# A graph kernel's rows gathered by hand: 16 groups to a loop body, three buffers, five hand tiles in pass one

## The chip, the cores and the metric

The kernel runs on one core of a Trainium2 chip. The metric is the device time of one execution in microseconds (us), lower is better. A core has five engines with queues of their own: PE (TensorE, matmul), DVE (VectorE), ACT (ScalarE), POOL (GpSimd) and SP (SyncE). Each of SP, ACT and POOL can issue DMAs.

## The reference

400,000 edges, sorted by their target node, join 12,500 nodes of 128 float32 features. Two layers follow each other:

```python
hr = einsum('ni,rio->rno', x, weight)                     # 3 relations
h = segment_sum(hr[edge_type, src] * edge_weight, dst)    # pass one
x = layernorm(x + relu(h))
msg = silu(concat(x[src], x[dst], edge_attr) @ W1 + b1) @ W2 + b2   # pass two
agg = segment_sum(msg, dst) / max(count, 1)
upd = layernorm_affine(gate * x + (1 - gate) * tanh(concat(x, agg) @ Wt + bt))
out = layernorm(x + upd)      # gate = sigmoid(concat(x, agg) @ Wg + bg)
```

## The kernel before

Five phases run one after the other, each a block of the five engines' programs with a barrier behind it:

1. `phase_tables` computes the table `hr` (three rows of 512 bytes per node) into DRAM, and on DVE the smallest and largest target block of every group (`extremes`, then `ranges`).
2. `phase_relational` is pass one.
3. `phase_nodes` does the first layernorm and writes the table `hs` of pass two.
4. `phase_messages` is pass two.
5. `phase_update` does the gate, tanh and the last two layernorms.

Both passes go through the edges in 391 groups of 1024. A group is 8 tiles of 128 edges, and each tile's 128 source rows have to be gathered from the table into a buffer `G` with one edge per partition. `in_bodies` writes `STEPS` = 8 groups out as a loop body and runs it 48 times; the last 7 groups stand behind the loop. The steps of a body carry the number `s`, the loop the number `i`, and `g` counts groups.

POOL gathers: one `indirect_dma_start` per tile of 128 rows (L358 in pass one, L790 in pass two). `G` is a ring of `RING` = 4 groups. In pass one POOL waits before group g until DVE has finished step g-3 (`step_done`, which a drain at the end of DVE's step counts); in pass two until DVE has added group g-4 into `pre` (`h_added`).

The last `BY_HAND` = 2 tiles of step 7 are not gathered by POOL. Their 256 rows are fetched "by hand": `by_row` loads some row offsets into registers of SP or ACT (one load per call) and then issues one DMA of 512 bytes per row (L106). SP's queue fetches one tile and ACT's the other, into one buffer `GH` (`mGH` in pass two). The buffer comes free once per body (`hand_free`), and its consumer is step 7. In pass one SP runs through its 128 rows in calls of 16 as soon as the buffer is free, and ACT does 64 rows at step 0 and 64 at step 4, each time behind a wait until DVE has finished that step. In pass two the rows are spread: SP takes 28, 28, 24, 24, 24 at its steps 3 to 7, ACT takes 20 behind the silu of step 7 and then 16, 16, 16, 16, 16, 16 and 12 behind those of steps 0 to 6.

The row offsets of the hand tiles are computed at the head of pass one. DVE does three operations over 12,544 numbers that lie in one partition (L461, L464, L465), SP and ACT wait for them, and SP stores one half for pass two.

Per group, pass one builds one-hot matrices on DVE (L427, L431), multiplies them with the gathered rows on PE (L509), and adds the result to `HU` on DVE (`back`, L440). A group whose edges cross from one block of 128 target nodes into others repeats that for each of them. Pass two is alike, with matmuls for the edge and the target part, an addition of the gathered rows on DVE (L968 for hand tiles, L969 for the others) and a silu on ACT (L852).

Of the kernel before, what the change touches and what calls it, by code (L numbers as in the profile page):

```python
# [27 lines left out]
P = 128  # L28
# [4 lines left out]
NREL = 3  # L33
# [5 lines left out]
STEPS = 8  # L39
BY_HAND = 2  # L40
SP_SHARES = (28, 28, 24, 24, 24)
ACT_SHARES = (20, 16, 16, 16, 16, 16, 16, 12)
# [6 lines left out]
HALVES = -(-GROUPS // HALF)  # L49
EPAD = GROUPS * GE  # L50
# [28 lines left out]
def by_hand(i, s):  # L79

    return s == STEPS - 1 and i is not BODIES


def tiles_of(i, s):

    if by_hand(i, s):
        return GROUP - BY_HAND
    return LAST_TILES if is_last(i, s) else GROUP


def landed(i, s):


    per_body = STEPS // RING * GROUP - (BY_HAND if s % RING == RING - 1 else 0)
    return 16 * (per_body * i + GROUP * (s // RING) + tiles_of(i, s))
# [20 lines left out]
class Build:  # L116


    def __init__(self, nc, stack):
        self.nc, self.stack = nc, stack  # L120
# [4 lines left out]
    def sem(self, name):  # L125
        return self.stack.enter_context(self.nc.semaphore(name))
# [12 lines left out]
def phase_tables(nc, keep, xT, w0, dst_tiles, hr):  # L139
# [4 lines left out]
    with ExitStack() as stack:  # L144
# [4 lines left out]
        dst_i = b.sb("dst_i", [P, TILES], I32)  # L149
        ext = b.sb("ext", [P, 2, GROUPS])  # L150
# [11 lines left out]
        dst_loaded = b.sem("dst_loaded")  # L162
        xT_loaded = [b.sem(f"xT_loaded{i}") for i in range(2)]
# [8 lines left out]
        passed = keep["passed"]  # L172
        block = stack.enter_context(nc.Block())

        @block.sync
        def _(sp):
            sp.dma_start(w0_sb[:, :], w0).then_inc(w0_loaded, 16)
            with sp.Fori(0, CHUNKS // 2) as i:
                for s in range(2):

                    sp.wait_ge(mm_done, CH * (2 * i + s + 1))
                    sp.dma_start(xT_sb[s][:, :], xT[:, ds((2 * i + s) * CH * P, CH * P)]).then_inc(xT_loaded[s], 16)
                with sp.If(i == 0):
                    sp.dma_start(dst_i[:, :], dst_tiles).then_inc(dst_loaded, 16)

# [54 lines left out]
        def _(dve):  # L240
# [8 lines left out]

            def ranges():  # L250
# [34 lines left out]
            with dve.Fori(0, CHUNKS // 2) as i:  # L285
# [7 lines left out]
                with dve.If(i == 1):  # L293
                    extremes()
                with dve.If(i == CHUNKS // 4):
                    ranges()


def phase_relational(nc, keep, meta, wts, hand, hand_at, hr, update_weights):
# [5 lines left out]
    with ExitStack() as stack:  # L305
# [10 lines left out]
        GH = b.sb("GH", [P, BY_HAND * P])  # L316
        hand_src, hand_typ = (b.sb(f"hand_{n}", [1, BY_HAND * (BODIES + 1) * P], I32) for n in ("src", "typ"))
        hand_idx = hand_typ
# [27 lines left out]
        hand_loaded, hand_ready, hand_free = b.sem("hand_loaded"), b.sem("hand_ready"), b.sem("hand_free")  # L346
        hand_stored = b.sem("hand_stored")
        hand_sp = [b.sem(f"hand_sp{i}") for i in range(4)]
        hand_act = [b.sem(f"hand_act{i}") for i in range(4)]
        passed = keep["passed"]  # L350
        block = stack.enter_context(nc.Block())

        @block.gpsimd
        def _(pool):
            def gather(s, tiles):
                for u in range(tiles):
# [3 lines left out]
                        in_offset=bass.IndirectOffsetOnAxis(ap=idx[s // HALF][:, col:col + 1], axis=0),  # L360
                    ).then_inc(gathered[s % RING], 16)

            def step(i, s, g):
                if s % HALF == 0:
                    pool.wait_ge(idx_ready, 2 * i + s // HALF + 1)

                wait_apart(pool, step_done, g + 3, passed)
                gather(s, tiles_of(i, s))
# [4 lines left out]
        def _(sp):  # L373
            sp.dma_start(hand_src[:, :], hand[0:1, :]).then_inc(hand_loaded, 16)
            sp.dma_start(hand_typ[:, :], hand[1:2, :]).then_inc(hand_loaded, 16)
# [5 lines left out]
            sp.wait_ge(hand_ready, 3)  # L381
            sp.dma_start(hand_at, hand_src[:, :]).then_inc(hand_stored, 16)
            with sp.Fori(0, BODIES) as i:
                wait_apart(sp, hand_free, i + 1, passed)
                for r in range(0, P, 16):
                    by_row(nc, sp, mybir.EngineType.SP, hr, hand_idx[0:1, ds(2 * i * P + r, 16)], range(r, r + 16),
                           GH[:, 0:P], hand_sp)
            sp.wait_ge(hand_stored, 16)

        @block.scalar  # L390
        def _(act):
# [5 lines left out]
            act.wait_ge(hand_ready, 3)  # L397
            act.wait_ge(folded, 2)
            nc.scalar.activation(keep["w2b"][:, :], fold_ps[:, 0:2 * D], ACT.Copy)
            nc.scalar.activation(whole[:, 0, :], fold_ps[0:1, 2 * D:4 * D], ACT.Copy).then_inc(b2b_ready, 1)  # L400
            def step(i, s, g):
                m = s // HALF
                if s % HALF == 0 and not (i is BODIES and m == 1):
                    act.wait_ge(step_done, RING + 1 + g + 1)
                    load(2 * i + m + 1, 1 - m)
                if s % HALF == 0 and i is not BODIES:
                    if m == 0:
                        wait_apart(act, hand_free, i + 1, passed)
                    for r in range(m * P // 2, (m + 1) * P // 2, 16):
                        by_row(nc, act, mybir.EngineType.Activation, hr, hand_idx[0:1, ds((2 * i + 1) * P + r, 16)],  # L410
                               range(r, r + 16), GH[:, P:2 * P], hand_act)

            in_bodies(act, step)

        @block.vector
        def _(dve):
# [7 lines left out]
            def one_hot(out, rel_t, ready, count, k, s):  # L424

                m, c0 = s // HALF, (s % HALF) * GROUP
# [8 lines left out]
            def back(g, s):  # L435
# [5 lines left out]
                with dve.If(lo < hi):  # L441
                    with dve.Fori(lo + 1, hi + 1) as k:
# [16 lines left out]
            dve.sem_inc(hand_free, 1)  # L459
            dve.wait_ge(hand_loaded, 32)  # L460
            nc.vector.scalar_tensor_tensor(out=hand_idx[:, :], in0=hand_src[:, :], scalar=float(NREL), in1=hand_typ[:, :],  # L461
                                           op0=ALU.mult, op1=ALU.add).then_inc(hand_ready, 1)
            dve.wait_ge(hand_ready, 1)
            nc.vector.tensor_scalar(hand_idx[:, :], hand_idx[:, :], float(ROW_BYTES), None, ALU.mult).then_inc(hand_ready, 1)  # L464
            nc.vector.tensor_scalar(hand_src[:, :], hand_src[:, :], float(ROW_BYTES), None, ALU.mult).then_inc(hand_ready, 1)  # L465
# [11 lines left out]
            def step(i, s, g):  # L477
                if s % HALF == 0:
                    dve.wait_ge(dst_ready, 2 * i + s // HALF + 1)
# [6 lines left out]
                else:  # L486
                    back(g - 1, (s - 1) % STEPS)
                m = s // HALF
                if s % HALF == 2 and not (i is BODIES and m == 1):
                    prepare(None, 1 - m, i + 1 + m)  # L490
# [6 lines left out]
        def _(pe):  # L497
# [7 lines left out]
            def aggregate(out, onehot, i, s):  # L505
                for u in range(GROUP):
                    h = u - GROUP + BY_HAND
                    rows = GH[:, h * P:(h + 1) * P] if by_hand(i, s) and h >= 0 else G[s % RING][:, u * P:(u + 1) * P]
# [3 lines left out]
            def step(i, s, g):  # L512
# [3 lines left out]
                pe.wait_ge(gathered[s % RING], landed(i, s))  # L516
                if by_hand(i, s):
                    for n in range(4):
                        pe.wait_ge(hand_sp[n], 4 * P * (i + 1))
                        pe.wait_ge(hand_act[n], 4 * P * (i + 1))  # L520
# [38 lines left out]
def phase_nodes(nc, keep, x, w1sd, b1, x1, x1T, hs):  # L559

    HU, Hd, ps, ident, eps = keep["HU"], keep["Hd"], keep["ps"], keep["ident"], keep["eps"]
    with ExitStack() as stack:
# [38 lines left out]
        def _(sp):  # L601
# [6 lines left out]
            with sp.Fori(0, CHUNKS // 2) as i:  # L608
                for s in range(2):

                    wait_apart(sp, summed, 2 * (2 * i + s) + 1, passed)
                    sp.dma_start(x_in[s][:, :, :], rows(x, 2 * i + s)).then_inc(x_loaded[s], 16)

# [117 lines left out]
def phase_messages(nc, keep, meta, edges, dst_row, hand, w1e, hs):  # L731
# [3 lines left out]
    with ExitStack() as stack:  # L735
# [14 lines left out]
        GH = b.sb("mGH", [P, BY_HAND * P])  # L750
        hand_rows = [b.sb(f"mhand_rows{i}", [1, n], I32) for i, n in enumerate((P, P))]
# [693 lines left out]
```

## Time and profile before

| | |
|---|---|
| median of 3 runs | 8069.07 us (8067.14 to 8079.42) |
| the profiled execution | 8077.28 us, of which the span of its instructions is 8075.5 us |
| POOL busy | 73% of the span |
| PE busy | 60% |
| DVE busy | 46% |
| ACT busy | 8% |

Busy time leaves out register, branch, semaphore and DMA-issuing instructions, so SP shows none and ACT little. A group of instructions is listed with its count, its busy time, its mean, the idle time of the engine just before them and what ended it; "issue" is a wait for nothing that the profile shows. Times in a timeline are from the start of the span.

### The profile page before, as it was taken

The page shows a single profiled execution, that of the slowest core. Times are in us where ns is not written, and L with a number is a line of the kernel's source. Part 1 is how long each engine was busy: PE and PEld are TensorE (multiplying, and loading weights), DVE is VectorE, ACT ScalarE, POOL GpSimd, SP SyncE. Part 2 cuts the span into 40 slices and gives each one's busy share as a digit, 9 for nine tenths or more (in the row PEclk, how much of TensorE's full clock was granted, in tenths as well). Part 3 has the DMA queues.
Part 4 walks back from the last instruction along what each step waited for, and adds up shares of the span by engine and source line. Part 5 has one row for each costly group of instructions (what it writes and reads, how often), then busy time and mean ns, then how long its engine had stood idle before and what let it go on. Part 6 is the DMA issues. An engine that isn't in the chain of part 4 may idle for free. (4 is left out here: it accounts for less than half of the span.)

```text
span 8075.5 us, 154461 instructions
## 1 busy us (share of the span) xinstructions
PE 4827.9 (60%) x27831; PEld 4418.8 (55%) x27832; DVE 3727.6 (46%) x8516; ACT 666.3 (8%) x776; POOL 5906.8 (73%) x6154
## 2 busy tenths in 40 slices
PE   5333434444444444444567767777777777877877
PEld 3333333344444444444556666666667777777774
DVE  4333333344444444444634444444445555555557
ACT  1000000000000000000111111111111111111115
POOL 4777777777777777777367777777777777777766
PEclk6655566666666666676788888888888998999998
DMA  4222222222222222222444444444444444444442
GB/s 159 57 56 57 56 56 56 56 57 57 56 56 56 57 56 57 56 57 56 135 149 138 135 142 135 138 138 138 139 135 139 139 134 142 134 139 142 134 124 83
DMA packets 451304, 808.89 MB, mean 100 GB/s; under 512 B 178985, under 2 KB 242639, under 8 KB 448623
## 3 DMA queue, kind: packets, MB, share of 16 engines
q0 software_dynamic: 193856, 397.40, 19.2%
q1 hardware_dynamic: 157944, 342.49, 12.7%
q10 hardware_dynamic: 98746, 62.62, 2.7%
q14 instruction: 738, 6.05, 0.2%
q8 instruction: 20, 0.33, 0.0%
HBM read 756.91 MB, written 45.03 MB: 99 GB/s over the span
## 5 line engine op out<-in xcount | busy, mean ns | idle before, releaser
L358 POOL DMA_INDIRECT G<-hr,idx x3029 | 2883.3, 952 | 980.7 <-issue 972.5
L790 POOL DMA_INDIRECT mG<-hs,mmeta_sb x3029 | 2858.2, 944 | 950.5 <-issue 906.4
L509 PE MATMUL ps<-G,S 128*128 128x128 f32 x6064 | 1286.8, 398 | 1764.6 <-DMA G<-hr,idx 1680.3
L509 PEld LDWEIGHTS ps<-G,S 128*128 128x128 f32 x6064 | 1209.6, 305 | 1833.3 <-issue 942.7
L1003 PE MATMUL ps<-Hd,ST 128*128 x6256 | 1047.4, 336 | 929.9 <-DVE ST L886 920.8
L1003 PEld LDWEIGHTS ps<-Hd,ST 128*128 128x128 f32 x6256 | 961.5, 243 | 1085.2 <-issue 1085.2
L969 DVE TENSOR_TENSOR pre<-ps,mG 128x1024 f32<-128x1024 f32 (+1 forms) x391 | 465.6, 1191 | 1326.5 <-DMA mG<-hs,mmeta_sb 1118.1
L431 DVE TENSOR_SCALAR S<-ps,rel,w_sb 128x128 f32<-128x128 f32 x3128 | 1033.1, 404 | 14.3
L1009 PE MATMUL ps<-A,mS 128*128 128x129 f32 x6256 | 834.1, 290 | 0.0
L1009 PEld LDWEIGHTS ps<-A,mS 128*128 128x128 f32 x6256 | 811.1, 209 | 0.0
L997 PE MATMUL ps<-w1e_sb,ea 128*128 128x256 f32 x3128 | 741.5, 380 | 9.3 <-DMA ea<-in_edges 9.3
L440 DVE TENSOR_TENSOR HU<-HU,ps 128x128 f32 x391 | 112.2, 287 | 1301.5 <-PE ps L509 1259.8
L852 ACT ACTIVATE A<-pre 128x1024 f32<-128x1024 f32 x391 | 413.6, 1058 | 2809.8 <-DVE pre L969 2705.7
L997 PEld LDWEIGHTS ps<-w1e_sb,ea 128*128 128x128 f32 x3128 | 564.9, 191 | 70.1 <-issue 9.5
L886 DVE TENSOR_TENSOR ST<-dst_all,ps 128x1024 f32<-128x1024 int32 x391 | 476.4, 1218 | 273.6 <-issue 208.5
L509 PE MATMUL ps<-G,S_x 128*128 128x128 f32 x1492 | 346.1, 425 | 362.5 <-DVE S_x L431 362.5
L509 PEld LDWEIGHTS ps<-G,S_x 128*128 128x128 f32 x1492 | 319.9, 326 | 388.1 <-DVE S_x L431 388.1
L882 DVE TENSOR_TENSOR mS<-ps,mrel 128x1024 f32<-128x1024 f32 x391 | 478.9, 1225 | 13.4
L695 ACT ACT_TABLE_LOAD x7 | 9.0, 1283 | 3795.2 <-PEq L305 3789.9
L427 DVE TENSOR_SCALAR rel<-dstf,neg_kb 128x8 f32<-128x8 f32 x391 | 100.1, 256 | 470.2 <-issue 470.2
L431 DVE TENSOR_SCALAR S_x<-ps,rel_x,w_sb 128x128 f32<-128x128 f32 x776 | 256.3, 404 | 3.6
L1003 PE MATMUL ps<-Hd,ST_x 128*128 x1552 | 210.4, 294 | 0.0
(131 smaller groups left out, 2640.2 us busy)
## 6 DMA issues: line engine op xcount, KB each, us to landing
dst_all<-in_dst_row SPq DMA_DIRECT2D x391, 512.0 KB
ea<-in_edges SPq DMA_DIRECT2D x391, 256.0 KB
mGH<-hs ACTq DMA_DIRECT2D x6164, 0.5 KB
GH<-hr SPq DMA_DIRECT2D x6144, 0.5 KB
GH<-hr ACTq DMA_DIRECT2D x6144, 0.5 KB
mGH<-hs SPq DMA_DIRECT2D x6144, 0.5 KB
G<-hr,idx POOLq DMA_INDIRECT x3029
mG<-hs,mmeta_sb POOLq DMA_INDIRECT x3029
```

Of the source, the lines that this page charges most:

```text
L358: nc.gpsimd.indirect_dma_start(out=G[s % RING][:, u * P:(u + 1) * P], out_offset=None, in_=hr, in_offset=bass.IndirectOffsetOnAxis(ap=idx[ ...
L431: last = nc.vector.tensor_scalar(out[:, u * P:(u + 1) * P], iota_ps, rel_t[:, u:u + 1], w_sb[m][:, c0 + u:c0 + u + 1], ALU.is_equal, ALU.mult)
L440: nc.vector.tensor_tensor(HU[:, ds(lo * UW, D)], HU[:, ds(lo * UW, D)], acc, ALU.add).then_inc(acc_free, 1)
L509: last = nc.tensor.matmul(out, onehot[:, u * P:(u + 1) * P], rows, start=(u == 0), stop=(u == GROUP - 1))
L790: nc.gpsimd.indirect_dma_start(out=G[s % RING][:, u * P:(u + 1) * P], out_offset=None, in_=hs, in_offset=bass.IndirectOffsetOnAxis(ap=meta ...
L852: nc.scalar.activation(A[s % 2][:, :, 0:D], pre[s % 2][:, :].rearrange("p (u f) -> p u f", u=GROUP), ACT.Silu).then_inc(silu_done, 1)
L882: return nc.vector.tensor_tensor(out[:, :].rearrange("p (u n) -> p u n", u=GROUP), nodes, dsts, ALU.is_equal)
L886: return nc.vector.tensor_tensor(out[:, :], dst_all[s % RING][:, :], node_ps[:, ds(k)].to_broadcast([P, GE]), ALU.is_equal)
L969: nc.vector.tensor_tensor(pre[s % 2][:, 0:n], h_ps[s % 2][:, 0:n], G[s % RING][:, 0:n], ALU.add).then_inc(h_added, 1)
L997: last = nc.tensor.matmul(h_ps[s % 2][:, 2 * v * P:2 * (v + 1) * P], ea[s % RING][:, v * P:(v + 1) * P], w1e_sb[:, :], start=(2 * v * P % ...
L1003: last = nc.tensor.matmul(h_ps[s % 2][:, u * P:(u + 1) * P], onehot_T[:, u * P:(u + 1) * P], Hd[:, ds(k * D, D)], start=False, stop=True, ...
L1009: last = nc.tensor.matmul(out, onehot[:, u * P:(u + 1) * P], A[s % 2][:, u, :], start=(u == 0), stop=(u == GROUP - 1))
```

## The change

- A loop body has 16 groups (`STEPS` = 16) and runs 24 times; the last 7 groups still stand behind the loop. POOL, PE, DVE, SP and ACT all have the longer body.
- Hand tiles stand at steps 7, 11 and 15 (`HAND_AT`), each with a buffer of its own (`GH0` to `GH2`). Pass one has 2, 1 and 2 of them, pass two 2, 1 and 1. Where a step has one hand tile, SP and ACT fetch 64 rows of it each.
- In pass one SP goes through its 128, 64 and 128 rows in calls of up to 28. ACT does 84 rows at each of steps 0, 4 and 8 and 68 at step 12 (`ACT_HALVES`), the first 84 of slot 0 at step 0 and the other 44 at step 4. In pass two both queues take 20 rows at steps 0 to 3 and 16 at steps 4 to 14.
- The row offsets are computed in `phase_tables`: DVE does three operations on 128 partitions x 150 numbers behind `extremes` in iteration 1, SP stores the result to DRAM at the end of that phase. The three operations and the two loads of 49 KB at the head of pass one are gone. Both passes load their offsets per body and slot (up to 512 bytes) from DRAM.
- Semaphores of the first two phases are cleared by SP behind its last load in `phase_nodes`.

```diff
-STEPS = 8
-BY_HAND = 2
-SP_SHARES = (28, 28, 24, 24, 24)
-ACT_SHARES = (20, 16, 16, 16, 16, 16, 16, 12)
+STEPS = 16
+HAND_AT = (7, 11, 15)
+HAND_TILES = ((2, 1, 2), (2, 1, 1))
+SP_STEPS = ((0, 20), (0, 20), (0, 20), (0, 20), (0, 16), (0, 16), (0, 16), (1, 16), (1, 16), (1, 16), (1, 16),
+            (2, 16), (2, 16), (2, 16), (2, 16), (None, 0))
+ACT_STEPS = SP_STEPS
+ACT_HALVES = (((0, 0, 84),), ((0, 84, 128), (1, 0, 40)), ((1, 40, 64), (2, 0, 60)), ((2, 60, 128),))
+MOST_ROWS = 28
...
+def by_hand(i, s, n):
+    return HAND_TILES[n][HAND_AT.index(s)] if s in HAND_AT and i is not BODIES else 0
...
+def hand_part(engine, slot, n):
+    return (engine, 0, P) if HAND_TILES[n][slot] == 2 else (1, engine * P // 2, P // 2)
...
@@ phase_tables, SP, behind its loop @@
+            sp.wait_ge(hand_done, 3)
+            sp.dma_start(hand_at.rearrange("a (p w) -> p a w", p=P), hand_off[:, :, :]).then_inc(hand_stored, 16)
+            sp.wait_ge(hand_stored, 16)
@@ phase_tables, DVE, behind extremes() @@
+            def hand_offsets():
+                dve.wait_ge(hand_loaded, 16)
+                nc.vector.scalar_tensor_tensor(out=hand_off[:, 0, :], in0=hand_sb[:, 0, :], scalar=float(NREL), in1=hand_sb[:, 1, :],
+                                               op0=ALU.mult, op1=ALU.add).then_inc(hand_done, 1)
+                nc.vector.tensor_scalar(hand_off[:, 1, :], hand_sb[:, 0, :], float(ROW_BYTES), None, ALU.mult).then_inc(hand_done, 1)
+                dve.wait_ge(hand_done, 2)
+                nc.vector.tensor_scalar(hand_off[:, 0, :], hand_off[:, 0, :], float(ROW_BYTES), None, ALU.mult).then_inc(hand_done, 1)
...
@@ pass one, SP @@
             with sp.Fori(0, BODIES) as i:
-                wait_apart(sp, hand_free, i + 1, passed)
-                for r in range(0, P, 16):
-                    by_row(nc, sp, mybir.EngineType.SP, hr, hand_idx[0:1, ds(2 * i * P + r, 16)], range(r, r + 16),
-                           GH[:, 0:P], hand_sp)
+                for j in range(len(HAND_AT)):
+                    wait_apart(sp, hand_free, len(HAND_AT) * i + j + 1, passed)
+                    wait_apart(sp, hand_loaded[0][j], 16 * (i + 1), passed)
+                    rows_of(sp, mybir.EngineType.SP, 0, j, 0, hand_part(0, j, 0)[2], hand_sp[j])
+                    hand_load(sp, 0, j, i + 1)
@@ pass one, ACT @@
+            def take(i, j, first, end):
+                if first == 0:
+                    wait_apart(act, hand_free, len(HAND_AT) * i + j + 1, passed)
+                    wait_apart(act, hand_loaded[1][j], 16 * (i + 1), passed)
+                rows_of(act, mybir.EngineType.Activation, 1, j, first, end, hand_act[j])
+                if end == hand_part(1, j, 0)[2]:
+                    hand_load(act, 1, j, i + 1)
             def step(i, s, g):
+                if s % HALF == 0:
+                    h, m = half_of(i, s)
+                    if not (i is BODIES and s // HALF == (REST - 1) // HALF):
+                        act.wait_ge(step_done, RING + 1 + g + 1)
+                        load(h + 1, 1 - m)
+                    if i is not BODIES:
+                        for j, first, end in ACT_HALVES[s // HALF]:
+                            take(i, j, first, end)
@@ pass one, head of DVE @@
-            nc.vector.scalar_tensor_tensor(out=hand_idx[:, :], in0=hand_src[:, :], scalar=float(NREL), in1=hand_typ[:, :],
-                                           op0=ALU.mult, op1=ALU.add).then_inc(hand_ready, 1)
-            dve.wait_ge(hand_ready, 1)
-            nc.vector.tensor_scalar(hand_idx[:, :], hand_idx[:, :], float(ROW_BYTES), None, ALU.mult).then_inc(hand_ready, 1)
-            nc.vector.tensor_scalar(hand_src[:, :], hand_src[:, :], float(ROW_BYTES), None, ALU.mult).then_inc(hand_ready, 1)
@@ phase_nodes, SP, behind its loop @@
+            for sem in keep["spent"]:
+                sp.sem_clear(sem)
```

## Rows read from the trace of the kernel before

**Rows 1.** Page, section 1: busy us (share of the span) xinstructions.
```profile
PE 4827.9 (60%) x27831; PEld 4418.8 (55%) x27832; DVE 3727.6 (46%) x8516; ACT 666.3 (8%) x776; POOL 5906.8 (73%) x6154
```

**Rows 2.** Groups of POOL over the span: xcount | busy us, mean ns | idle before, releasers.
```profile
L358 POOL DMA_INDIRECT G<-hr,idx x3029 | 2883.3, 952 | 980.7 <-issue 972.5 <-DVEq L491 6.4 <-DVE idx L420 1.8
L790 POOL DMA_INDIRECT mG<-hs,mmeta_sb x3029 | 2858.2, 944 | 950.5 <-issue 906.4 <-DMA mmeta_sb<-in_meta 33.4 <-DVE pre L969 10.7
```

**Rows 3.** Windows of 309.7 us, one in each pass: busy us (xinstructions), granted clock, DMA.
```profile
3300.00:3609.70 309.70, 147.40 (x736) 140.08 (x736) 148.61 (x478) 0.00 (x0) 234.06 (x249) 0.69 0.22 56
4300.00:4609.70 309.70, 223.67 (x1328) 206.20 (x1328) 133.43 (x177) 38.98 (x36) 233.90 (x249) 0.85 0.46 137
```

**Rows 4.** POOL's timeline where body 44 of pass one ends and body 45 begins.
```profile
3617.93 0.94 POOL L358 DMA_INDIRECT G<-hr,idx  x1 [0.30 <-issue]
3619.18 0.94 POOL L358 DMA_INDIRECT G<-hr,idx  x1 [0.30 <-issue]
```

**Rows 5.** POOL's timeline at the start of pass one.
```profile
110.27 18.97 POOL L358 DMA_INDIRECT G<-hr,idx  x1 [56.90 <-issue]
129.53 7.13 POOL L358 DMA_INDIRECT G<-hr,idx  x1 [0.30 <-issue]
136.97 0.94 POOL L358 DMA_INDIRECT G<-hr,idx  x1 [0.30 <-issue]
```

**Rows 6.** DVE's timeline at the start of pass one.
```profile
109.18 13.21 DVE L461 SCALAR_TENSOR_TENSOR hand_typ<-hand_src,hand_typ 1x12544 int32<-1x12544 int32 x1
122.42 6.68 DVE L464 TENSOR_SCALAR hand_typ<-hand_typ 1x12544 int32<-1x12544 int32 x1
129.03 6.68 DVE L465 TENSOR_SCALAR hand_src<-hand_src 1x12544 int32<-1x12544 int32 x1
...
142.08 0.23 DVE L427 TENSOR_SCALAR rel<-dstf,neg_kb 128x8 f32<-128x8 f32 x1 [1.43 <-issue]
```

**Rows 7.** POOL's timeline, first gather of pass two.
```profile
4059.75 0.98 POOL L790 DMA_INDIRECT mG<-hs,mmeta_sb  x1 [26.41 <-DMA mmeta_sb<-in_meta]
```

**Rows 8.** ACT's timeline in pass one, step 4 of body 44.
```profile
3596.05 0.36 ACTq L393 DMA_DIRECT2D meta_sb<-in_meta  x1
...
3598.37 25.93 ACTq L106 DMA_DIRECT2D GH<-hr  x64
```

**Rows 9.** Waits of SP over the span: waiter <- releaser: us in total, times, longest.
```profile
SPq L113 <- DVEq L485: 1186.4, 47, 36.4
```

**Rows 10.** Waits of all engines from 400 to 3900 us, same columns.
```profile
PE ps L509 <- DMA GH<-hr: 54.3, 8, 9.6
...
POOL G L358 <- DVEq L491: 6.1, 20, 0.3
```

**Rows 11.** DVE's timeline in pass one: step 7 of body 44 goes into HU.
```profile
3629.51 0.29 DVE L440 TENSOR_TENSOR HU<-HU,ps 128x128 f32 x1 [5.25 <-PE ps L509]
```

**Rows 12.** ACT's timeline in pass two, step 7 of body 12.
```profile
5072.79 1.06 ACT L852 ACTIVATE A<-pre 128x1024 f32<-128x1024 f32 x1 [7.52 <-DVE pre L969]
5074.63 6.92 ACTq L106 DMA_DIRECT2D mGH<-hs  x20
```

**Rows 13.** DVE's timeline in pass two, step 7 of body 12 and the step after it.
```profile
5071.81 0.95 DVE L969 TENSOR_TENSOR pre<-ps,mG 128x768 f32<-128x768 f32 x1
...
5076.43 1.22 DVE L886 TENSOR_TENSOR ST<-dst_all,ps 128x1024 f32<-128x1024 int32 x1 [3.38 <-issue]
```

**Rows 14.** POOL's timeline in phase_tables.
```profile
42.65 10.72 POOL L200 MEMSET HU<- 128x12642 f32 x1
```

**Rows 15.** DVE's timeline in phase_tables, the first copies behind extremes.
```profile
40.39 1.49 DVE L291 COPY hr_stage<-ps 128x384 f32<-128x384 f32 x3 [0.34 <-issue]
```

**Rows 16.** DVE's timeline in phase_update, one small operation twice.
```profile
7902.39 0.17 DVE L1299 SCALAR_TENSOR_TENSOR sh<-umv,rs 128x7 f32<-128x7 f32 x1
...
7913.91 1.48 DVE L1299 SCALAR_TENSOR_TENSOR sh<-umv,rs 128x7 f32<-128x7 f32 x1
```

**Rows 17.** POOL's timeline beside the second of them.
```profile
7913.29 2.08 POOL L1147 TENSOR_TENSOR x1b<-x_sb,beta_sb 128x896 f32<-128x896 f32 x1
```

## Prediction: what the change should do

> **What bounds the kernel.** The page's first section says little at first sight: no engine is busy all the time, and POOL leads with 73% [rows 1]. The groups of POOL show why it is the bound all the same [rows 2]. Nearly all its busy time is the two gathers, 3029 instructions each, and nearly all its idle time is put down to "issue", the pause between one gather and the next. Read together: in pass two (2858.2 + 950.5 - 26.1) / 3029 = 1.249 us per gather, where 26.1 us is the wait ahead of the first one [rows 2, 7] (26.41 less the usual 0.30). In pass one the same sum with the 56.9 us ahead of the first gather taken out is (2883.3 + 980.7 - 56.9) / 3029 = 1.257 us, a little more; where that excess sits comes below. A window in the midst of each pass shows 249 gathers in 309.7 us and PE, DVE and ACT far from full [rows 3]. The pitch holds over a loop's return too: the last gather of body 44 and the first of body 45 start 1.25 us apart [rows 4]. And POOL hardly ever waits for a buffer: 20 times in 3500 us of pass one, at most 0.3 us, which is the pause it makes anyway [rows 10]. So each pass lasts its number of gathers times 1.249 us, and what other engines do counts only where it stops POOL.
>
> **Fewer gathers in pass one.** Before, 48 bodies leave out 2 tiles each: 3125 - 96 = 3029 gathers. After, 24 bodies leave out 5 in pass one: 3125 - 120 = 3005. Pass two leaves out 4 in 24 bodies, 96 again, so its number stays. The gain is 24 x 1.249 = 30.0 us, if SP and ACT keep up with more rows.
>
> **The head of pass one.** The first gather takes 18.97 us and the second 7.13, where every other takes 0.94 [rows 5]; against a pitch of 1.249 the two cost (129.53 - 110.27 - 1.249) + (136.97 - 129.53 - 1.249) = 24.2 us. With them taken out pass one has the pitch of pass two: 1.257 - 24.2 / 3029 = 1.249. DVE meanwhile runs the three long operations over the hand offsets, from 109.18 to 135.71 [rows 6]. The first gather ends at 129.24, 0.14 us behind the end of L464 (129.10), and the second at 136.66, 0.95 us behind the end of L465 (135.71), its own length. The first gather of pass two, with no such neighbour, takes 0.98 us [rows 7]. So I take the stall for the work of these operations, and the change moves them away: 24.2 us gained. What is late next? DVE's first one-hot starts 6.4 us behind L465 [rows 6]; that chain (weights, the fold, six small operations) then starts near 110, so the one-hot stands near 116, and step 0's drain near 122. POOL first needs that drain at step 3, 24 gathers on, at 110.27 + 30.0 = 140. Nothing takes the place of the stall.
>
> **The moved operations.** They now run in phase_tables on 128 x 150 numbers, behind `extremes`, ahead of the copies that DVE starts at 40.39, three back to back since they were due earlier [rows 15]. Every us that they add there delays the stores behind them, and I count it in full. The trace has none of this shape; small ones of DVE take 0.17 to 0.23 us [rows 6, 16], and with 150 numbers and two waits I take 1.3 us for the three. Below, the bound is nothing. Above, it comes from POOL: the memset of HU starts at 42.65 and ends at 53.37 [rows 14], and a DVE operation can be held until a POOL operation ends: the same small operation takes 0.17 us at one time and 1.48 at another, ending at 7915.39 where POOL's ends at 7915.37 [rows 16, 17]. Held by the memset, the last of the three would end near 53.4, which is 13.0 us behind 40.39. I take the low price, since the three stand some 2 us ahead of the memset, and keep 13.0 for the range. The SBUF page of the Trainium skill ("SBUF — State Buffer", section "Who interferes with whom") states that VectorE and GpSimd share a pair of ports which one instruction holds to its end, for VectorE in a two-port mode; by that rule the hold by the memset happens if it begins first, and the sum would be 12 us less gain, while rows 16 and 17 agree that an operation waits for its neighbour's end. SP's store of the offsets waits for them behind its last load, well ahead of ACT's last stores: nothing. Its clearing of semaphores in phase_nodes follows its last load, while the other engines still work: nothing.
>
> **The hand rows of pass one.** A body now lasts 123 x 1.249 = 153.6 us and each queue has 320 rows (before: 128 in 77.4 us).
> SP waits 1186.4 / 47 = 25.2 us in each body for its buffer [rows 9], so 128 rows take some 52.2 us, 0.41 each; 320 take 131 of 153.6 us. With three buffers each of its slots is refilled as soon as it is free, about ten steps ahead of its use. Covered.
> ACT takes 3596.05 to 3624.30, 28.25 us, for its loads and 64 rows [rows 8], at most 0.441 us a row. A part of 84 rows takes 37.1 us at that price, against 40.0, 37.5 and 38.7 us that POOL spends on the four steps (32, 30, 31 gathers); the last part of 68 rows takes 30.0. Sum 141 of 153.6 us, and calls of 28 rows save register loads. The tight place is the last part: it starts behind step 12 and is due at step 15, as now from step 4 to 7, at 30.0 us instead of 28.25. That place is late already: PE waited 8 times for GH, up to 9.6 us [rows 10]. It costs nothing while POOL has its lead: in body 44 PE waited for these rows, DVE's add came at 3629.8 [rows 11], and POOL needs the step behind it only 24 gathers after 3619.18 [rows 4], at 3649.1. Lead 19.3 us, 1.8 of it used up. I cost the edit at nothing; without that lead it would be 1.8 x 24 = 43 us.
>
> **The hand rows of pass two.** A step with 20 rows takes ACT 5072.79 to 5081.55, 8.76 us [rows 12], against 8 x 1.249 = 9.99 of POOL; SP now has at most 20 rows a step instead of 28. The last rows due at step 7 (and 15) are 16 instead of 12, 4 x 6.92 / 20 = 1.4 us later. DVE's add of step 7 in body 12 ends at 5072.76 [rows 13]; POOL needs it at 4059.75 + (13 x 62 + 24) x 1.249 = 5096, a lead of 23 us. Nothing.
>
> **The sum.** 30.0 + 24.2 - 1.3 = 52.9 us. The profiled execution took 8077.28 us, 8.2 over the median; it would come to 8024.4, and the median of 8069.07 to 8016. The likeliest case alone ranges from 8010 to 8021 (0 to 1.3 us for the moved operations, some us of scatter: the three runs span 12).
>
> **Rivals.**
> - The memset holds a moved operation: 13.0 in place of 1.3, 8028. For it, rows 16 and 17; against it, the order in the queue. Chance 0.22.
> - The stall at the head belongs to the first gathers themselves and stays: 30.0 - 1.3 = 28.7, 8040. Against it, pass two's first gather [rows 7] and the matching ends [rows 5, 6]. Chance 0.06.
> - Hand rows of pass one come too late, POOL stops at the ring. It needs ACT's 68 rows to take over 30.0 + 17.5 us, 0.70 a row; beyond that each us costs 24, and from 2.2 us a body nothing is gained. Nothing shows such a price. Chance 0.04, anywhere up to 8069 or more.
> - The other side: POOL pays for its loop's return with the longer body. DVE idles 3.38 us at "issue" ahead of the first operation behind a return [rows 13]. If POOL bore that in both passes, 48 x 3.38 = 162 us, 8016 + 162 = 8178; it decides from 52.9 / 48 = 1.1 us a return. Against it: POOL shows none now [rows 4], and the number of returns halves. Chance 0.03. "Runtime: NRT & Kernel Launch" of the Trainium skill ("Instruction fetch mechanics") states that a taken branch out of the fetched window costs a fetch; by that a longer body is the one to pay.
> - The likeliest case keeps 0.62, and 0.03 is left for what I don't see.
>
> From these, faster by over 0.2% (16 us, about what a measurement of this kernel can tell from no change) has 0.94, within 0.2% 0.02, slower 0.04. The range reaches from 8006 (scatter below the likeliest case) to 8032, over the memset's case.
>
> **What would show it.** 3005 gathers in pass one, 3029 in pass two, both at 1.249 us; the first two gathers of pass one at 0.94; the copies behind `extremes` near 41.7 and not near 54; the first gather still near 110; POOL's waits for DVE's drain and for `pre` at most 0.3 us. I am wrong if the first gather is long with no DVE operation beside it, if gaps over 1.3 us stand ahead of a step's first gather (late rows), or if one stands at every 123rd gather (the return).

## The result, and the profile after

The changed kernel takes 8035.87 us (median of 5 runs, 8031.84 to 8039.25) against 8068.41 us of the kernel before on the same chip (5 runs, 8065.35 to 8079.42): ratio 0.9959, 95% interval 0.9946 to 0.9972. That is 32.5 us less where 52.9 were forecast, and 8036 lies outside the range of 8006 to 8032. The profiled execution took 8031.84 us with a span of 8029.7; it stands beside one of before that was 8 us over its median, so that the two spans, 8029.7 and 8075.5, differ by more than the medians do.

The page's first section and POOL's two groups, against [rows 1, 2]:

```profile
PE 4752.0 (59%) x27831; PEld 4333.6 (54%) x27832; DVE 3701.3 (46%) x8540; ACT 635.4 (8%) x751; POOL 5860.2 (73%) x6130
```

```profile
L423 POOL DMA_INDIRECT G<-hr,idx x3005 | 2836.5, 944 | 987.3 <-issue 945.7 <-DVEq L566 40.0 <-DVE idx L499 1.5
L892 POOL DMA_INDIRECT mG<-hs,mmeta_sb x3029 | 2858.4, 944 | 950.4 <-issue 905.6 <-DMA mmeta_sb<-in_meta 35.9 <-DVE pre L1057 8.8
```

The number of gathers is as forecast, and the mean of pass one has fallen from 952 to 944 ns: the two long gathers are gone. But 40.0 us of POOL's idle time in pass one now end with VectorE's drain (L566), where it was 6.4. The start of pass one in POOL's timeline, against [rows 5]:

```profile
99.67 1.29 POOL L423 DMA_INDIRECT G<-hr,idx  x1 [49.63 <-issue]
101.26 0.96 POOL L423 DMA_INDIRECT G<-hr,idx  x1 [0.30 <-issue]
102.52 0.94 POOL L423 DMA_INDIRECT G<-hr,idx  x1 [0.30 <-issue]
```

From 99.67 to the end of the last gather at 3873.86 it is 3774.2 us. 3004 pitches of 1.249 and one gather make 3752.9; so 21 us went into stalls that the sum did not have. Pass one of the kernel before took 3807.2 us, 33.0 more, which is the 30.0 and the 24 of the prediction less these 21. Eleven gaps of over 1.5 us from one gather's start to the next hold nearly all of it (20.9 us over the pitch). One of 0.3 us stands at the head, the others ahead of the first gather of a step: 16.5 us at the steps 3, 4 and 12 of the bodies 17 to 22, and 4.0 us at step 8 of the bodies 7, 12, 16, 18 and 20. The largest, in POOL's timeline, at step 4 of body 22:

```profile
3540.69 0.94 POOL L423 DMA_INDIRECT G<-hr,idx  x1 [4.93 <-DVEq L566]
```

The waits from 400 to 3900 us, against [rows 10]; below them two of SyncE over the span, against [rows 9]:

```profile
PE ps L587 <- DMA GH<-hr: 416.8, 35, 22.6
...
POOL G L423 <- DVEq L566: 39.7, 63, 4.9
```

```profile
SPq L144 <- DVEq L562: 289.3, 20, 21.3
SPq L144 <- DVEq L558: 158.6, 19, 18.1
```

TensorE waited 35 times for hand rows, 416.8 us in all, where it was 8 times and 54.3. SyncE has time left: (289.3 + 158.6) / 24 = 18.7 us a body. ScalarE has none. Its timeline over body 21, against [rows 8]:

```profile
3365.62 0.36 ACTq L460 DMA_DIRECT2D meta_sb<-in_meta  x1
3366.14 0.35 ACTq L461 DMA_DIRECT2D w_sb<-in_wts  x1
3369.10 32.42 ACTq L137 DMA_DIRECT2D GH<-hr  x84
3401.77 0.36 ACTq L460 DMA_DIRECT2D meta_sb<-in_meta  x1
3402.29 0.36 ACTq L461 DMA_DIRECT2D w_sb<-in_wts  x1
3404.73 16.35 ACTq L137 DMA_DIRECT2D GH<-hr  x44
3421.25 0.23 ACTq L407 DMA_DIRECT2D hand_rows<-hand_at  x1
3423.74 14.48 ACTq L137 DMA_DIRECT2D GH<-hr  x40
3438.46 0.36 ACTq L460 DMA_DIRECT2D meta_sb<-in_meta  x1
3438.99 0.36 ACTq L461 DMA_DIRECT2D w_sb<-in_wts  x1
3441.18 8.43 ACTq L137 DMA_DIRECT2D GH<-hr  x24
3449.77 0.23 ACTq L407 DMA_DIRECT2D hand_rows<-hand_at  x1
3452.26 23.28 ACTq L137 DMA_DIRECT2D GH<-hr  x60
3475.78 0.36 ACTq L460 DMA_DIRECT2D meta_sb<-in_meta  x1
3476.30 0.36 ACTq L461 DMA_DIRECT2D w_sb<-in_wts  x1
3478.70 26.22 ACTq L137 DMA_DIRECT2D GH<-hr  x68
3505.08 0.23 ACTq L407 DMA_DIRECT2D hand_rows<-hand_at  x1
3524.05 0.36 ACTq L460 DMA_DIRECT2D meta_sb<-in_meta  x1
```

From the load at 3365.62 to the last row at 3504.92 ScalarE never waits. Then it does, for 19 us, until the drain of step 0 of the next body. What goes on meanwhile is in the timelines of PE and DVE:

```profile
3512.12 2.90 PE L587 MATMUL ps<-G,S 128*128 128x128 f32 x12 [16.27 <-DMA GH<-hr]
3514.81 0.67 PE L587 MATMUL ps<-GH,S 128*128 128x128 f32 x4
3519.19 2.93 PE L587 MATMUL ps<-G,S_x 128*128 128x128 f32 x12 [3.71 <-DVE S_x L510]
```

```profile
3515.68 0.29 DVE L519 TENSOR_TENSOR HU<-HU,ps 128x128 f32 x1 [10.02 <-PE ps L587]
3516.22 0.23 DVE L506 TENSOR_SCALAR rel_x<-dstf,neg_kb 128x8 f32<-128x8 f32 x1 [0.25 <-issue]
3516.49 2.64 DVE L510 TENSOR_SCALAR S_x<-ps,rel_x,w_sb 128x128 f32<-128x128 f32 x8
3523.14 0.29 DVE L525 TENSOR_TENSOR HU<-HU,ps 128x128 f32 x1 [4.00 <-PE ps L587]
```

TensorE gets its last hand row of step 15 7 us behind ScalarE's last issue (3512.12, after 16.27 us of waiting). VectorE adds at 3515.68; step 15 crosses into a new block of nodes here, which costs a second one-hot and add (3516.22 to 3523.43); behind that comes the drain of step 0 (the instruction that counts the step as done), which frees ScalarE at 3524.05. So from one load of step 0 to the next it is 3524.05 - 3365.62 = 158.4 us, where POOL's body has 153.6. This is a closed loop: drain of step 0, 320 rows, landing, step 15, drain of step 0.

The trace gives it for all bodies. From a body's first row to its last ScalarE takes 135.8 us (median of 24). From that last row to the first of the next body it takes 13.9 to 22.9 us: about 15 in most bodies and 18.9 to 22.9 in nine of them, of which seven cross into a new block at step 15 and two (the bodies 1 and 2) have late rows. Together 150 or 155 to 159. The mean of the returns is 17.7 us, and 135.8 + 17.7 = 153.5. That this is POOL's body would say little by itself, as engines that wait for each other share one period. But the returns hold no slack: in 22 of 23, TensorE waited at step 15 for hand rows, most often over 10 us. So a loop takes some 151 us of work without a crossing and 158 with one, against 153.6. The crossings stand close together late in the pass (behind the bodies 15, 17, 18, 20 and 21), lateness is not made good there, and POOL meets its ring.

The first phase, VectorE's timeline against [rows 15]:

```profile
36.26 0.36 DVE L289 TENSOR_SCALAR ext<-ext 128x391 f32<-128x391 f32 x1
36.54 0.31 DVE L294 SCALAR_TENSOR_TENSOR hand_off<-hand_sb 128x150 int32<-128x150 int32 x1
36.76 0.23 DVE L296 TENSOR_SCALAR hand_off<-hand_sb 128x150 int32<-128x150 int32 x1
37.03 1.41 DVE L298 TENSOR_SCALAR hand_off<-hand_off 128x150 int32<-128x150 int32 x1
38.36 2.11 DVE L341 COPY hr_stage<-ps 128x384 f32<-128x384 f32 x4
```

The three moved operations take 0.31, 0.23 and 1.41 us.

### The profile page after: what moved, and what is told of

Same layout as the page of the kernel before. It is cut to its first block and busy times, and to the rows that moved or that the text cites. A ratio compares the mean times of both kernels' runs of the same rounds, so it can differ in the third digit from the quotient of the medians.

```text
span 8029.7 us, 159653 instructions
## 1 busy us (share of the span) xinstructions
PE 4752.0 (59%) x27831; PEld 4333.6 (54%) x27832; DVE 3701.3 (46%) x8540; ACT 635.4 (8%) x751; POOL 5860.2 (73%) x6130
## 5 line engine op out<-in xcount | busy, mean ns | idle before, releaser
L423 POOL DMA_INDIRECT G<-hr,idx x3005 | 2836.5, 944 | 987.3 <-issue 945.7
L587 PE MATMUL ps<-G,S 128*128 128x128 f32 x6016 | 1214.1, 383 | 1784.0 <-DMA G<-hr,idx 1208.8
L587 PEld LDWEIGHTS ps<-G,S 128*128 128x128 f32 x6016 | 1137.3, 290 | 1854.4 <-issue 1273.1
L1091 PE MATMUL ps<-Hd,ST 128*128 x6256 | 1007.7, 327 | 796.9 <-DVE ST L971 796.8
L1091 PEld LDWEIGHTS ps<-Hd,ST 128*128 128x128 f32 x6256 | 928.3, 235 | 951.6 <-issue 949.6
L1057 DVE TENSOR_TENSOR pre<-ps,mG 128x1024 f32<-128x1024 f32 (+2 forms) x391 | 465.4, 1190 | 1083.1 <-DMA mG<-hs,mmeta_sb 840.5
L1085 PE MATMUL ps<-w1e_sb,ea 128*128 128x256 f32 x3128 | 785.6, 396 | 152.1 <-issue 115.3
L1085 PEld LDWEIGHTS ps<-w1e_sb,ea 128*128 128x128 f32 x3128 | 590.1, 199 | 227.2 <-issue 136.4
L1055 DVE TENSOR_TENSOR pre<-ps,mGH 128x128 f32<-128x128 f32 (+1 forms) x72 | 24.2, 336 | 518.3 <-DMA mGH<-hs 510.9
```

Of the source, the lines that this page charges most:

```text
L423: nc.gpsimd.indirect_dma_start(out=G[s % RING][:, u * P:(u + 1) * P], out_offset=None, in_=hr, in_offset=bass.IndirectOffsetOnAxis(ap=idx[ ...
L587: last = nc.tensor.matmul(out, onehot[:, u * P:(u + 1) * P], rows, start=(u == 0), stop=(u == GROUP - 1))
L1057: nc.vector.tensor_tensor(pre[s % 2][:, 0:n], h_ps[s % 2][:, 0:n], G[s % RING][:, 0:n], ALU.add).then_inc(h_added, 1)
L1085: last = nc.tensor.matmul(h_ps[s % 2][:, 2 * v * P:2 * (v + 1) * P], ea[s % RING][:, v * P:(v + 1) * P], w1e_sb[:, :], start=(2 * v * P % ...
L1091: last = nc.tensor.matmul(h_ps[s % 2][:, u * P:(u + 1) * P], onehot_T[:, u * P:(u + 1) * P], Hd[:, ds(k * D, D)], start=False, stop=True, ...
```

## Experiments

Three theories of the 21 us. **1, a loop**: ScalarE waits for the drain of step 0 and its 320 rows, their landing and the work behind them are as long as the body. **2, late landing alone**: the single rows of both queues back up in the DMA engines (they land 3 to 7 us behind the last issue of a run, against 1.2 to 2.6 before, by the landing times in the trace), whatever ScalarE waits for. **3, the longer bodies**: instruction queues move 14 MB where it was 6.4, so engines get their instructions late. Each kernel is the changed one with one edit, timed against the kernel before on the same chip. There were three chips, on which the kernel before took 8072.2, 8079.7 and 8074.3 us (8068.4 beside the changed kernel), so that times are to be compared by their ratios, and single runs by their traces. "Gaps" is what POOL's gathers of pass one took over the pitch of 1.249 us, from its timeline, in gaps of over 1.5 us.

**Rows ahead of the wait.**

```diff
-ACT_HALVES = (((0, 0, 84),), ((0, 84, 128), (1, 0, 40)), ((1, 40, 64), (2, 0, 60)), ((2, 60, 128),))
+ACT_HALVES = (((0, 0, 84),), ((0, 84, 128), (1, 0, 36)), ((1, 36, 64), (2, 0, 56)), ((2, 56, 128),))
...
+                    for j, first, end in parts[:1]:
+                        take(i, j, first, first + MOST_ROWS)
                     if not (i is BODIES and s // HALF == (REST - 1) // HALF):
                         act.wait_ge(step_done, RING + 1 + g + 1)
                         load(h + 1, 1 - m)
...
+                    for n, (j, first, end) in enumerate(parts):
+                        if n > 0 or first + MOST_ROWS < end:
+                            take(i, j, first + (MOST_ROWS if n == 0 else 0), end)
```

> In pass one ScalarE issues the first call of each part (28 rows) ahead of its wait for the aggregate of that step and of the two loads of metadata and weights behind it; nothing else changes. Theory 1, a loop: ScalarE waits for VectorE's drain of step 0, issues a body's 320 rows in some 139 us, they land 5 to 7 us later, and VectorE can only then go on, so that a delay at one step 15 comes back at the next; with the wait 28 rows later the loop has some 11 us more room. POOL then never waits in pass one, the gaps ahead of its gathers (21 us in sum) go, and the time is 8010 to 8020 us. Theory 2, the rows of both queues land late because one DMA engine serves them all, whatever ScalarE waits for: the gaps stay and the time is 8030 to 8040 us. Theory 3, the longer loop bodies make the engines fetch their instructions late: 8030 to 8040 us too.

The edit also moved four rows from step 4 to step 12 (84, 80, 84 and 72 rows instead of 84, 84, 84 and 68), which the expectation leaves out. If anything, more rows behind step 12 make them later.

8020.26 us (5 runs), ratio 0.9937 (0.9924 to 0.9951). TensorE's waits for hand rows fall from 416.8 to 17.8 us:

```profile
PE ps L590 <- DMA GH<-hr: 17.8, 2, 10.3
```

This is theory 1's result. The rows land no sooner here (on SyncE 5.1 to 6.5 us behind the last issue of a run, against 4.4 to 6.7 in the changed kernel), so landing alone (2) is out. Gaps of 8.4 us are left, but for the 0.3 at the head all at the first gathers of steps 0 and 8. For those POOL needs `idx`, which VectorE makes two steps ahead, behind the add of the step before; where that one crosses into a new block it comes late (made at 3336.13, the gather at 3337.23 in body 21). Five of these gaps stand in the same bodies as the 4.0 us at step 8 in the changed kernel, though TensorE hardly waits for hand rows any more. The crossings are there in every kernel; what differs is when POOL's own gathers land. From the end of a step's last gather to its last landing it is 1.6 us in the kernel before (median of pass one, longest 2.8), 3.8 in the changed one (longest 11.7) and 4.3 here (longest 15.3). So late landing has a part of the loss that the loop does not explain, an estimated 4 of the 21 us. It was not tried alone.

**Fewer rows for ScalarE.**

```diff
-ACT_HALVES = (((0, 0, 84),), ((0, 84, 128), (1, 0, 40)), ((1, 40, 64), (2, 0, 60)), ((2, 60, 128),))
+ACT_HALVES = (((0, 0, 76),), ((0, 76, 128), (1, 0, 24)), ((1, 24, 40), (2, 0, 56)), ((2, 56, 128),))
...
-    return (engine, 0, P) if HAND_TILES[n][slot] == 2 else (1, engine * P // 2, P // 2)
+    if HAND_TILES[n][slot] == 2:
+        return engine, 0, P
+    share = 88 if n == 0 else P // 2
+    return (1, 0, share) if engine == 0 else (1, share, P - share)
```

> In pass one SyncE takes 88 instead of 64 rows of the middle buffer's tile and ScalarE 40; the rows in all stay 640 a body, and so does what the DMA engines move. Theory 1 (ScalarE's loop): its loop is some 9 us shorter, POOL's gaps in pass one go, 8010 to 8022 us. Theory 2 (one DMA engine behind): the same rows land as late, 8030 to 8040 us. Theory 3 (instruction fetch): 8030 to 8040 us.

8014.15 us (5 runs), ratio 0.9932 (0.9918 to 0.9945), the fastest of all: 58.0 us under the kernel before. Gaps 3.6 us; TensorE's waits for hand rows 243.0. As many rows go through the DMA engines in as long a body (theories 2 and 3), and most of the gaps are gone with 24 rows of ScalarE. Landing is a little sooner as well (POOL's gathers 3.2 us in the median, the longest 6.8), so this run alone does not part the loop from late landing.

**More calls.** `MOST_ROWS = 28` becomes 16.

> A call of hand rows in pass one takes 16 rows at most and not 28: 20 loads of registers instead of 13 on each queue and body, with the same rows; ScalarE's 320 rows take an estimated 7 to 10 us longer. Theory 1 (ScalarE's loop is as long as the body): nearly all of it comes on top in each of 24 bodies, 8130 to 8270 us. Theory 2 (the DMA engine that serves the rows is the limit, the queues run ahead of it): a slower issue changes nothing or helps, 8025 to 8040 us. Theory 3: 8030 to 8045 us.

8090.35 us (11 runs), ratio 1.0022 (1.0013 to 1.0031): 51 us more than the changed kernel by the ratios, and 0.2% slower than before. Gaps 73.2 us, 52.3 more; that is the whole loss.

```profile
PE ps L587 <- DMA GH<-hr: 692.4, 47, 28.3
```

The direction is theory 1's alone, the size is not (8130 to 8270 was expected). The expectation's seven more loads are SyncE's; ScalarE, whose parts start anew at each step, goes from 14 to 23. These nine cost 142.2 - 135.8 = 6.4 us a body, 0.7 us each. The rows, issued more slowly, land sooner (2.1 to 4.5 us behind the last issue on ScalarE, against 2.9 to 6.6), and a shorter first load (1.3 us for 16 offsets, 2.0 for 28) lets the first row go sooner, which together shortens the return from 17.7 to 14.9 us in the mean. 142.2 + 14.9 = 157.1, 3.5 us over POOL's 153.6, and 24 x 3.5 = 84: the gaps of 73 and a lead of POOL's that was used up first. So theory 2 had a part of the truth here too: late landing is a term of the loop, some 2 us of it.

**Four tiles.** `HAND_TILES = ((2, 1, 1), (2, 1, 1))`, ScalarE's four parts 64 rows each.

> Pass one has four tiles by hand as the second pass has (two, one and one), in the same bodies of 16 groups with the same three buffers: 24 more gathers on POOL (24 x 1.249 = 30 us), 64 rows a part on ScalarE. Theory 1 (ScalarE's loop) and theory 2 (the DMA engine of the rows): no gaps of POOL in pass one, 8036 + 30 - 21 = 8045 us, 8040 to 8050. Theory 3 (the longer bodies by themselves): the gaps stay, 8036 + 30 = 8066 us, 8060 to 8070.

8044.76 us (6 runs), ratio 0.9969 (0.9957 to 0.9981). The gaps are 0.3 us, the one at the head. The same bodies of 16 groups with the same buffers: theory 3 is out. So the bodies by themselves cost nothing that shows, and the fifth tile is what fills ScalarE. POOL's gathers land in 1.9 us here (median).

**The head of pass one.** Two kernels put useless long operations of VectorE back at the head, three (the diff) or the last two alone.

```diff
             dve.sem_inc(hand_free, len(HAND_AT))
+            nc.vector.scalar_tensor_tensor(out=old_typ[:, :], in0=HU[0:1, 0:12544], scalar=3.0, in1=HU[0:1, 0:12544],
+                                           op0=ALU.mult, op1=ALU.add).then_inc(iota_ready, 1)
+            dve.wait_ge(iota_ready, 2)
+            nc.vector.tensor_scalar(old_typ[:, :], old_typ[:, :], 512.0, None, ALU.mult)
+            nc.vector.tensor_scalar(old_src[:, :], HU[0:1, 0:12544], 512.0, None, ALU.mult)
```

> The changed kernel with three long operations of VectorE on one partition (1x12544: a scalar_tensor_tensor and two tensor_scalars, of no use, nothing waits for their result but VectorE) put where the kernel before had its offsets, at the head of pass one. Theory: VectorE's long operations hold up POOL's gathers, so the first two gathers of pass one take some 19 and 7 us again instead of 1.3 and 1.0, and the time is 24 us more (8060). Rival: the two long gathers came from something else that moved with the change (the loads ahead of them, the wait for the offsets): they take 1 us and the time stays at 8036.

8059.26 us (one run, on a chip where the kernel before took 8079.7). POOL's pass one lasts 3796.7 us, 22.5 more than in the changed kernel. POOL's and VectorE's timelines:

```profile
103.49 18.98 POOL L424 DMA_INDIRECT G<-hr,idx  x1 [52.72 <-issue]
122.77 7.13 POOL L424 DMA_INDIRECT G<-hr,idx  x1 [0.30 <-issue]
```

```profile
102.41 13.21 DVE L540 SCALAR_TENSOR_TENSOR old_typ<-HU 1x12544 f32<-1x12544 f32 x1
115.65 6.68 DVE L543 TENSOR_SCALAR old_typ<-old_typ 1x12544 f32<-1x12544 f32 x1
122.26 6.68 DVE L544 TENSOR_SCALAR old_src<-HU 1x12544 f32<-1x12544 f32 x1
```

The same 18.98 and 7.13 us as [rows 5], beside other operations of the same length: the cause is theirs. The first gather began while the scalar_tensor_tensor had 12 us to run, and ended 0.14 us behind the end of the tensor_scalar that followed (122.33), so that both kinds hold it up.

> The same with the two tensor_scalars alone (6.7 us each). If any operation of VectorE holds POOL's gathers up while it runs, the first gathers lose some 11 to 13 us in sum. If only the scalar_tensor_tensor with its two operands in SBUF does, they take 1.3 and 1.0 us, and the time is that of the changed kernel.

8040.22 us (one run, the same chip). One gather is long:

```profile
102.06 12.46 POOL L424 DMA_INDIRECT G<-hr,idx  x1 [52.02 <-issue]
114.83 0.96 POOL L424 DMA_INDIRECT G<-hr,idx  x1 [0.30 <-issue]
```

```profile
100.98 6.67 DVE L540 TENSOR_SCALAR old_typ<-HU 1x12544 f32<-1x12544 f32 x1
107.58 6.67 DVE L541 TENSOR_SCALAR old_src<-HU 1x12544 f32<-1x12544 f32 x1
```

It ends 0.27 us behind the end of the second operation (114.25). In both kernels, then, the gather that began during one long operation was held through the next one that followed at once, but not through a third (122.26 to 128.94 above). 11.5 us were lost at the head and POOL's pass one is only 7.6 longer (3781.8 against 3774.2), as its later gaps are smaller (17.7 us in sum, 19.6 in the kernel with three operations, 20.5 in the changed one). Whether that is more than scatter is not shown. "SBUF — State Buffer" of the Trainium skill (section "Who interferes with whom") states that VectorE and GpSimd share a pair of ports, that an instruction of VectorE in a two-port mode, which a tensor_scalar can enter, holds it to its end, and that one with two inputs in SBUF contends with a GpSimd instruction that reads SBUF; these timelines agree that both kinds hold a gather up.

> The kernel before, for a second trace of it: the first gather of pass one started at 110.27 us there, at 99.7 us in the changed kernel and at 99.4 to 106.4 us in four kernels that have the same work ahead of it. If that spread is chance, it starts anywhere from 99 to 111 us here too; if the change shortened the first phase by 10 us, it starts near 110 us again. The two long gathers (19 and 7 us) are there in either case.

8080.00 us in this run. The first gather started at 107.53, with the same 18.97 and 7.14 us. The nine kernels whose first phase has the moved operations started at 99.4 to 106.4, the two traces of before at 107.5 and 110.3. In before the metadata and weights that VectorE waits for came 6.3 us behind its waiting, in the others 1.9 to 2.3 us (perhaps because SyncE's two loads of 50 KB to one partition no longer stand beside them; this was not tried alone). So some 4 us were gained there that the prediction did not have. The rest of the 10 us is not explained; the nine spread over 7 us by themselves.

**Five tiles in pass two as well.** On top of the 88 and 40 rows, pass two gets `HAND_TILES[1] = (2, 1, 2)`, 20 rows at each of the 16 steps on both queues:

```diff
+ROWS_AT = (((0, 40, 20, 0),), ((0, 60, 20, 0),), ((0, 80, 20, 0),), ((0, 100, 20, 0),), ((0, 120, 8, 0), (1, 0, 12, 0)),
+           ((1, 12, 20, 0),), ((1, 32, 20, 0),), ((1, 52, 12, 0), (2, 0, 8, 0)), ((2, 8, 20, 0),), ((2, 28, 20, 0),),
+           ((2, 48, 20, 0),), ((2, 68, 20, 0),), ((2, 88, 20, 0),), ((2, 108, 20, 0),), ((0, 0, 20, 1),), ((0, 20, 20, 1),))
```

> The kernel with 88 and 40 rows of the middle buffer, and pass two with five tiles by hand in place of four: 20 rows at each of the 16 steps on each queue, the first 40 of a body at the steps 14 and 15 of the body before. 24 more gathers leave POOL (24 x 1.249 = 30 us). If both queues keep the pace (a step of 20 rows takes SyncE some 9.2 us and ScalarE some 8.4 us, of the 9.6 us of a step) and the 16 us of room that POOL's ring had in pass two are enough: 8014 - 30 = 7984 us, 7980 to 7992. If the rows come late, as in pass one of the changed kernel, POOL waits at the ring and 5 to 40 us of it are given back: 7990 to 8025.

8268.91 us (5 runs), ratio 1.0240 (1.0226 to 1.0254), far outside both. Its waits in pass two:

```profile
DVE pre L1068 <- DMA mG<-hs,mmeta_sb: 1357.3, 255, 12.8
...
POOL mG L901 <- DMA mmeta_sb<-in_meta: 214.9, 65, 5.6
```

POOL loses 272 us over the pitch in pass two, all ahead of the first gathers of steps 0, 4, 8 and 12, where it needs the next metadata. Its load took 9.4 us from issue to landing (median of 97, from the trace's landing times), where it is 3.6 us with four tiles.

```diff
                 act.wait_ge(h_added, RING + g + 1)
+                if s % HALF == 0 and not (i is BODIES and m == (REST - 1) // HALF):
+                    load(half_of(i, s)[0] + 1, 1 - m % 2)
                 nc.scalar.activation(...)
...
-                if s % HALF == 1 and not (i is BODIES and m == (REST - 1) // HALF):
-                    load(half_of(i, s)[0] + 1, 1 - m % 2)
```

> The kernel with five tiles by hand in both passes (8269 us), whose POOL waited 272 us in sum at the first gathers of steps 0, 4, 8 and 12 of pass two for ScalarE's load of metadata, which took 9.4 us from issue to landing where it took 3.6 us with four tiles. Here ScalarE issues that load one step earlier, ahead of the activation of step 4m and not behind the one of step 4m+1. If the load's place in ScalarE's queue is the whole loss: POOL's gaps go, 7984 to 7995 us. If the DMA engines cannot keep the pace of 640 single rows beside pass two's other transfers, everything lands later (the gathers too) and POOL stops at its ring instead: 8000 to 8260 us, and the load's landing stays at 9 us or more.

8146.94 us (5 runs), ratio 1.0090 (1.0076 to 1.0104). Of the 272 us of gaps 154 are left. But the load's landing is now at 11.4 us, the rows of SyncE land 13 to 16 us behind the last issue (with four tiles 3.6 to 4.9), and VectorE waits for `dst_all`:

```profile
DVE ST L982 <- DMA dst_all<-in_dst_row: 898.5, 302, 5.7
...
POOL mG L901 <- DMA mmeta_sb<-in_meta: 169.2, 65, 6.3
```

So in pass two 640 single rows a body, one in 0.24 us, are more than the DMA side carries beside the other loads. It isn't the bytes alone: from 4300 to 7600 us the kernel before moved 138 GB/s at a DMA share of 0.46, the one with five tiles 131 GB/s at 0.47. Which part of the DMA side is full was not tried by a run of its own. "DMA: Bandwidth & Descriptors" of the Trainium skill (section "Why a DMA increments its semaphore by 16 and not by 1") states that a transfer whose outer dimensions are all 1, as these rows are issued, goes through one engine, from SyncE's and ScalarE's queues the lowest-numbered; by that rule the rows of both queues share one of 16, and everything spread over all 16 waits for it. The traces agree in so far as the whole rises together while the mean share stays, and as packets of single rows on one queue overlap in time in at most 2% of cases, where those of gathers and large loads overlap in over 90%. An estimate from the packets' times: rows, their semaphore writes and a sixteenth of all other packets would fill such an engine to 0.6 of the time from 4300 to 7600 us with four tiles, and to 0.96 with five. The trace does not name a packet's engine, and a packet's time can hold waiting, so this supports the rule and does not show it.

## Why the prediction was wrong

- **What bounds the kernel** (gathers times 1.249 us, others count only where they stop POOL): held. Pass two, with 3029 gathers, took 3782.35 us against 3782.37; pass one with four tiles has its pitch to 0.3 us.
- **Fewer gathers**, 30.0 us: held, 3005 at the same pitch.
- **The head**, 24.2 us: held. The two gathers take 1.29 and 0.96 us; with the operations put back, pass one is 22.5 us longer, 23.9 of it at the head.
- **The moved operations**, 1.3 us: held. The copies start 1.74 us behind the end of `extremes` (36.62 to 38.36), where [rows 15] had 0.34: 1.4 us. The memset came at 39.32, behind them: that rival did not happen. Only the last of the three was long (1.41 us); POOL's reduction ran meanwhile, and whether it was the cause was not tried.
- **The hand rows of pass one**: this step failed. "I cost the edit at nothing" is 21 us. Its single figures were good (the parts of 84 rows of body 21 took 35.9 to 37.1 us against 37.1, all four with their loads 139.3 against 141). It compared each part with POOL's steps and the last one with a lead of 19.3 us once; it did not ask when the next body's first part may start. That part waits for the drain of step 0, and behind the last row lie landing (5 to 7 us in most bodies), step 15 (3.6), a block boundary in some bodies (7.5) and the drain of step 0: from the last row to the next load 10.2 to 19.1 us, 14.0 in the mean. 141 + 14 = 155, over 153.6: the prediction's own 141 left no room for a return that it did not name. The rival "Hand rows of pass one come too late, POOL stops at the ring" is what happened, with a chance of 0.04; it was given that by the price of one part (0.70 us a row) where the price of the round decides. The sign that the prediction had named for it, gaps over 1.3 us ahead of a step's first gather, is in the trace (up to 4.9). Nor did the step price what the rows do to other transfers: they land 3 to 7 us behind their issue and POOL's own gathers 3.8, which is a term of the round and an estimated 4 of the 21 us beside it.
- **Pass two**, nothing: held, but with less to spare than the 23 us said. One more tile there cost some 130 to 250 us, by the ratios.
- **The loop's return on POOL**: no gap at every 123rd gather, and none with four tiles.

Put together by the measured terms: 30.0 + 24.2 - 1.4 - 20.9 = 31.9 us against 32.5 measured. The 4 us at the metadata's load would make it 36; the ratio's interval, 0.9946 to 0.9972, is 23 to 44 us and holds both, so that this sum does not decide on the 4 us.

## What to carry to other kernels

A queue filled by hand is not judged by its busy share or part by part: follow it once round, from the wait that starts its first piece, through issue, landing and all that its last piece releases, back to that wait, and compare with the period of the engine that sets the pace. At equality lateness adds up, and here it showed late in the run. When one of two queues is full and the other idles 19 us a round, move work: 24 rows were worth 22 us here, the reordering 16 to 18. And an engine with 16 us of room for lateness says nothing about how many more small transfers the DMA side takes: look at the landing times. In pass one of the kernel with 88 and 40 rows those of POOL's gathers had doubled (1.6 to 3.2 us) while POOL lost only 3.6 us.

## What the runs showed of the hardware

- Loading registers from a tile takes ScalarE 0.6 us for 4 offsets, 1.3 for 16 and 2.0 for 28 (medians of pass one). A further call with the rows kept costs 0.7 us (6.4 us for nine).
- A long operation of VectorE (6.7 or 13.2 us, one partition) holds up a gather of POOL that begins during it (18.97 and 12.46 us instead of 0.94 to 1.3): until its end, and until the end of a second one that follows at once.
- Single rows of 512 bytes from two queues: at 640 in 153.6 us beside the gathers of pass one they land 3 to 7 us behind the issue; beside pass two's loads 9 to 16 us, and a load of 48 KB lands in 9.4 to 11.4 us instead of 3.6, at nearly the same DMA share (0.46 and 0.47).
